# Four-head graph attention: ScalarE instead of SyncE hands gathered chunks over and issues the index and list transfers

## The diff under test

In the four-head layers SyncE issues only the first transfers and then has no loop. ScalarE's loop waits at the head of a block for the next block's list, then for each chunk waits for the gathers, tells VectorE, reads the column and issues the index transfer, and after that waits for the shifted scores and takes the exponential. At the end of a block it issues the list transfer. Lists and indices run one block further ahead of the end than before (a larger `SPARE`), and ScalarE waits for these after the loop. The eight-head layer keeps SyncE's loop.

```diff
--- before.py
+++ after.py
@@ -24,7 +24,7 @@
 SLOTS = 4
 TAIL = 48
 LISTS = 4
-SPARE = ROUNDS * (SLOTS - 1)
+SPARE = ROUNDS * 2 * SLOTS
 MAX_WIN = -(-(N_EDGES + 3 * NT + ROUNDS * (TAIL + 2 * SLOTS)) // WIN)
 MAX_COLS = MAX_WIN * WIN
 MAX_CHUNKS = MAX_COLS // ROUNDS
@@ -943,20 +943,20 @@
             full = eng.snap((cols + (ROUNDS * SLOTS - 1)) // (ROUNDS * SLOTS))
             return full, eng.snap(full + (tail_cols + (TAIL_ROUNDS * SLOTS - 1)) // (TAIL_ROUNDS * SLOTS))
 
+        def load_idx(eng, col, k):
+
+            eng.dma_start(idx[:, k, :], g.neighbours[:, bass.ds(col, ROUNDS)]).then_inc(idx_in[k], 16)
+
+        def col_of(eng, at):
+            return eng.value_load(listed[0:1, bass.ds(at, 1), 1], min_val=0, max_val=MAX_COLS - ROUNDS)
+
+        def load_list(eng, i):
+
+            eng.dma_start(listed[:, bass.ds(i % LISTS * SLOTS, SLOTS), :], g.tile_of[bass.ds(i * SLOTS, SLOTS), :].unsqueeze(0)).then_inc(list_in, 16)
+
         with nc.Block(no_gpsimd_drain=True) as block:
             @block.sync
             def _(sp):
-                def load_idx(col, k):
-
-                    sp.dma_start(idx[:, k, :], g.neighbours[:, bass.ds(col, ROUNDS)]).then_inc(idx_in[k], 16)
-
-                def col_of(at):
-                    return sp.value_load(listed[0:1, bass.ds(at, 1), 1], min_val=0, max_val=MAX_COLS - ROUNDS)
-
-                def load_list(i):
-
-                    sp.dma_start(listed[:, bass.ds(i % LISTS * SLOTS, SLOTS), :], g.tile_of[bass.ds(i * SLOTS, SLOTS), :].unsqueeze(0)).then_inc(list_in, 16)
-
                 def next_block(i, passed):
                     at = sp.snap(i % LISTS * SLOTS)
                     sp.wait_ge(list_in, i * 16 + 16)
@@ -965,22 +965,22 @@
 
                         sp.wait_ge(gathered[k], passed)
                         sp.sem_inc(chunk_ready, 1)
-                        load_idx(col_of(at + k), k)
-
-                    load_list(i + 1)
+                        load_idx(sp, col_of(sp, at + k), k)
+
+                    load_list(sp, i + 1)
 
                 sure = min(SLOTS, (N_EDGES // N_NODES + 1) // ROUNDS)
                 for k in range(sure):
-                    load_idx(k * ROUNDS, k)
-                load_list(0)
-                load_list(1)
+                    load_idx(sp, k * ROUNDS, k)
+                load_list(sp, 0)
+                load_list(sp, 1)
                 if not qk:
                     sp.dma_start(bias_bc[:, :], bias_row.rearrange("(a n) -> a n", a=1).to_broadcast([P, D])).then_inc(bias_in, 16)
                 full, blocks = blocks_of(sp)
                 if sure < SLOTS:
                     sp.wait_ge(list_in, 32)
                 for k in range(sure, SLOTS):
-                    load_idx(col_of(k), k)
+                    load_idx(sp, col_of(sp, k), k)
                 if begin is not None:
                     loads, late, cleared_first, weights_in = begin
                     for dst, src in loads:
@@ -988,15 +988,16 @@
                     sp.wait_ge(vectors_cleared, len(cleared_first))
                     for dst, src in late:
                         sp.dma_start(dst, src).then_inc(weights_in, 16)
-                with sp.Fori(1, full) as i:
-                    next_block(i, i * (16 * ROUNDS))
-                with sp.Fori(full, blocks) as i:
-                    next_block(i, (i + full) * (16 * TAIL_ROUNDS))
-                for k in range(SLOTS):
-                    sp.wait_ge(gathered[k], (blocks + full) * (16 * TAIL_ROUNDS))
-                    sp.sem_inc(chunk_ready, 1)
-                sp.wait_ge(list_in, blocks * 16 + 16)
-                sp.sem_inc(list_seen, 1)
+                if qk:
+                    with sp.Fori(1, full) as i:
+                        next_block(i, i * (16 * ROUNDS))
+                    with sp.Fori(full, blocks) as i:
+                        next_block(i, (i + full) * (16 * TAIL_ROUNDS))
+                    for k in range(SLOTS):
+                        sp.wait_ge(gathered[k], (blocks + full) * (16 * TAIL_ROUNDS))
+                        sp.sem_inc(chunk_ready, 1)
+                    sp.wait_ge(list_in, blocks * 16 + 16)
+                    sp.sem_inc(list_seen, 1)
 
             @block.gpsimd
             def _(pool):
@@ -1180,9 +1181,17 @@
             def _(act):
                 act.sem_inc(act_weighted, SLOTS)
 
-                def weigh_block(i, rounds):
+                def weigh_block(i, rounds, passed):
                     step = ROUNDS // rounds
+                    if not qk:
+                        at = act.snap((i + 1) % LISTS * SLOTS)
+                        act.wait_ge(list_in, i * 16 + 32)
+                        act.sem_inc(list_seen, 1)
                     for k in range(SLOTS):
+                        if not qk:
+                            act.wait_ge(gathered[k], passed)
+                            act.sem_inc(chunk_ready, 1)
+                            load_idx(act, col_of(act, at + k), k)
                         n = act.snap(i * SLOTS + (k + 1))
                         act.wait_ge(shifted, n)
                         act.activation(wv[:, k, 0:ROUNDS + 1:step, :, dh], score[:, k, 0:ROUNDS + 1:step, :], ACT.Exp).then_inc(exped, 1)
@@ -1193,12 +1202,20 @@
                                     last = act.activation(wv[:, k, r, e, 0:dh], rows[:, k, r, v0 + e * dh:v0 + (e + 1) * dh], ACT.Copy,
                                                           scale=wv[:, k, r, e, dh:dh + 1])
                             last.then_inc(act_weighted, 1)
+                    if not qk:
+                        load_list(act, i + 2)
 
                 full, blocks = blocks_of(act)
                 with act.Fori(0, full) as i:
-                    weigh_block(i, ROUNDS)
+                    weigh_block(i, ROUNDS, (i + 1) * (16 * ROUNDS))
                 with act.Fori(full, blocks) as i:
-                    weigh_block(i, TAIL_ROUNDS)
+                    weigh_block(i, TAIL_ROUNDS, (i + 1 + full) * (16 * TAIL_ROUNDS))
+                if not qk:
+                    act.wait_ge(list_in, blocks * 16 + 32)
+                    act.sem_inc(list_seen, 1)
+                    for k in range(SLOTS):
+                        act.wait_ge(idx_in[k], blocks * 16 + 16)
+                        act.sem_inc(list_seen, 1)
                 if not qk:
                     for k in range(groups):
                         act.wait_ge(biased, k + 1)
```

## What the kernel has to compute

```python
def _gat_layer(h_in, W, a_s, a_d, b, src, dst, n):
    h = (h_in @ W).reshape(n, 4, 64)
    alpha_s = jnp.sum(h * a_s, axis=-1)
    alpha_d = jnp.sum(h * a_d, axis=-1)
    e = jax.nn.leaky_relu(alpha_s[src] + alpha_d[dst], 0.2)
    m = jax.ops.segment_max(e, dst, num_segments=n)
    ex = jnp.exp(e - m[dst])
    alpha = ex / jax.ops.segment_sum(ex, dst, num_segments=n)[dst]
    out = jax.ops.segment_sum(h[src] * alpha[:, :, None], dst, num_segments=n)
    return out.reshape(n, 256) + b

x = x + L0_gnn(_layernorm(x), ..., src, dst)      # eight-head attention with q, k and v
x = x + L0_ffn(_layernorm(x)[None], ...)[0]       # two of eight experts
h = gelu(_gat_layer(_layernorm(x), W0, ...))      # self loops added to the edges
h = gelu(_gat_layer(h, W1, ...))
x = x + h
x = x + L1_ffn(_layernorm(x)[None], ...)[0]
```

## Baseline

| what | value |
|---|---|
| time, median of 3 runs | 4207.02 us (4200.21 to 4211.65) |
| the profiled execution's own time | 4205.0 us |
| span of the profile | 4203.4 us |
| PE busy | 2624.2 us, 62% |
| DVE busy | 2289.8 us, 54% |
| ACT busy | 1459.6 us, 35% |
| POOL busy | 1822.5 us, 43% |

### One profiled run, no edit

One profiled execution on the slowest core, in us unless ns is written; L12 is line 12 of the kernel. 1 busy time (PEld: TensorE's weight loads), 2 busy tenths in 40 slices (PEclk: granted clock), 3 DMA queues, 4 the chain that ended last, 5 costly groups with the idle time before them and its releaser, 6 DMA issues. The chain is left out here.

```text
span 4203.4 us, 66031 instructions
## 1 busy us (share of the span) xinstructions
PE 2624.2 (62%) x14736; PEld 1851.9 (44%) x14737; DVE 2289.8 (54%) x6697; ACT 1459.6 (35%) x4330; POOL 1822.5 (43%) x1853
## 2 busy tenths in 40 slices
PE   7679985985455555364999744444446344445489
PEld 4465244621333333154999623333334233333378
DVE  5868986796577777654111234444445444444642
ACT  1037922595576766321444310010102100000144
POOL 0100001112677777520222356667674666666511
PEclk9589967997666666565999867677776667766689
DMA  4073005603666666322222123333332333333300
GB/s 151 15 181 100 0 3 132 177 34 100 161 181 181 177 178 181 104 63 58 76 76 76 55 80 90 89 86 92 89 90 60 87 88 91 90 90 89 68 29 18
DMA packets 257629, 397.69 MB, mean 95 GB/s; under 512 B 100256, under 2 KB 181710, under 8 KB 257302
## 3 DMA queue, kind: packets, MB, share of 16 engines
q0 software_dynamic: 97536, 292.40, 25.3%
q1 hardware_dynamic: 160022, 104.44, 9.3%
HBM read 356.63 MB, written 40.05 MB: 94 GB/s over the span
## 5 line engine op out<-in xcount | busy, mean ns | idle before, releaser
L1017 POOL DMA_INDIRECT gt_rows<-h_rows,gt_idx x912 | 950.6, 1042 | 452.6 <-issue 274.6
L1218 PE MATMUL gt_part<-gt_wv,all_ident 128*128 128x260 f32 x1824 | 676.8, 537 | 752.2 <-DVE gt_wv L1108 479.5
L1218 PEld LDWEIGHTS gt_part<-gt_wv,all_ident 128*128 128x128 f32 x1824 | 466.0, 268 | 962.8 <-DVE gt_wv L1108 550.4
L1218 PE MATMUL att_part<-att_wv,all_ident 128*128 128x264 f32 x912 | 370.5, 577 | 371.0 <-ACT att_wv L1193 173.4
L1017 POOL DMA_INDIRECT att_rows<-kv_rows,att_idx x456 | 495.1, 1086 | 196.9 <-issue 179.4
L1188 ACT ACTIVATE gt_wv<-gt_score 128x20 f32<-128x20 f32 (+1 forms) x240 | 56.7, 236 | 1276.6 <-issue 685.3
L1218 PEld LDWEIGHTS att_part<-att_wv,all_ident 128*128 128x128 f32 x912 | 247.9, 286 | 493.1 <-issue 336.9
L1193 ACT ACTIVATE att_wv<-att_rows,att_wv 128x32 f32<-128x32 f32 x1824 | 409.5, 308 | 113.3 <-issue 60.5
L1108 DVE TENSOR_TENSOR gt_wv<-gt_rows,gt_wv 128x1024 f32<-128x1024 f32 (+1 forms) x240 | 281.9, 1175 | 0.4 <-ACT gt_wv L1188 0.4
L1499 PE MATMUL ex_up<-ex_xe,ex_w 128*128 128x128 f32 x1760 | 207.7, 277 | 11.4 <-DVE ex_xe L1463 11.4
L1079 DVE TENSOR_TENSOR gt_prod<-gt_rows,gat_own 128x16 f32<-128x16 f32 (+1 forms) x240 | 43.0, 179 | 314.2 <-issue 109.4
(11 more groups left out here) (480 smaller groups left out, 5205.6 us busy)
## 6 DMA issues: line engine op xcount, KB each, us to landing
ex_w<-in_W SPq DMA_DIRECT2D x16, 1024.0 KB, 7.5
gt_rows<-h_rows,gt_idx POOLq DMA_INDIRECT x912
ixbs_parts_bc<-key_parts_s SPq DMA_DIRECT2D x14, 1024.0 KB
ixbs_parts_bc<-key_parts_s SPq DMA_DIRECT2D x28, 512.0 KB
ixbd_parts_bc<-key_parts_d SPq DMA_DIRECT2D x14, 1024.0 KB
ixbd_parts_bc<-key_parts_d SPq DMA_DIRECT2D x28, 512.0 KB
att_rows<-kv_rows,att_idx POOLq DMA_INDIRECT x456
y_rows<-ex_y POOLq DMA_DIRECT2D x55, 128.0 KB
```

The source lines that it names most:

```text
L1017: pool.indirect_dma_start(out=rows[:, k, r * ROUNDS // rounds, :], out_offset=None, in_=table, in_offset=bass.IndirectOffsetOnAxis(ap=idx[ ...
L1218: last = pe.matmul(part[:, k, 0:h * av], c.ident[:, :], wv[:, k, r, :, :].rearrange("p h f -> p (h f)"), start=(r == 0), stop=(r == ROUNDS ...
```

## A guess before measuring

GpSimd was taken to bound the four-head gather loops; 0.9 us (0.4 issue, 0.5 list and order) in each of 31 stalls, 28 us, less perhaps a few microseconds from removing SyncE, gave about +25 us: 4232 us, range 4165 to 4300 us.

## Measured

Change in run time: +0.52%.

The changed kernel takes 4219.72 us (median of 27 runs, 4206.07 to 4242.02); the kernel before takes 4198.36 us over its own 27 runs. The ratio is 1.0052, with a 95% interval of 1.0040 to 1.0065: slower by about 21 us, clear of noise.

What follows compares the result with a forecast made beforehand.

Steps and rivals of the forecast that it cites:

- the four-head layers are bound by GpSimd and that nothing leaves its stream: Four-head gather loops: 912 gathers take about 0.95 ms plus 0.26 ms on GpSimd, nothing removed there; other engines mostly have slack.
- SyncE's look-ahead is lost and the order costs: SyncE could hand over chunk k+1 while ScalarE awaited k's scores; now that hand-over stands behind the exponential of k.
- The term of 0.4 us for issuing indices, in each of 31 stalls,: ScalarE's column read, address arithmetic and index transfer lie on the path in a stall: about 0.4 us of issue each.
- The term of 0.5 us for list and order in each stall: List transfer after a block's last exponential, waited for almost at once, plus hand-over order: estimated 0.5 us per stall, 31 stalls.
- In steady state all this hides: Outside stalls, ScalarE's added issues and waits hide under the some 5 us that a chunk of four costs on GpSimd.
- The strongest way to the other side: SyncE's late hand-overs start many of 31 stalls; removing them saves a third of 149.2 us, giving 4157 us; faster 0.27.
- The longer ScalarE loop that stops now and then: A longer ScalarE loop that itself stops now and then would add more on the slow side, 4290 us.

## Afterwards

### Why the prediction was right, and where its terms were not

**The main cause.** In the changed kernel, the first hand-over of every block stands behind ScalarE's own list transfer: 1.24 us to issue it after the last exponential, then the wait until it has landed. At heads of blocks whose gathers had long ended, the next first scores start 2.51 us after the exponential (median; 1.05 us in the kernel before). With the transfer issued behind the first hand-over instead, it is 1.05 us again and the kernel ran at 1.0004 of the kernel before (0.9991 to 1.0018), against 1.0067 (1.0048 to 1.0086) and 1.0052 (1.0040 to 1.0065) in two measurements of the changed kernel. With the issue left in place and only the wait for its landing removed, the ratio was 1.0030 (1.0014 to 1.0045). So in time the landing is about half of the loss and the place of the issue most of the rest. The kernel with the early transfer ran on another chip, beside its own runs of the kernel before, and the changed kernel was not run there.

| kernel | ratio | exponential to first scores, median us | GpSimd's waits for weighted rows and indices, us |
|---|---|---|---|
| before | 1 | 1.05 | 156.2 |
| changed, two profiles | 1.0052 and 1.0067 | 2.51 and 2.45 | 147.2 and 180.4 |
| transfer issued behind the first hand-over | 1.0004 | 1.05 | 163.1 |
| landing not waited for | 1.0030 | 2.25 | 185.8 |
| transfer and wait done twice | 1.0088 | 5.4 | 190.2 |
| ScalarE only hands over | 0.9989 | 1.05 | 170.6 |
| ScalarE only issues | 1.0027 | 1.05 | 180.5 |

The last two columns are each from one execution, and the one with 147.2 us was quicker than all the timed runs of its kernel.

**The total.** The forecast was slower, 4232 us, by about 25 us; the result was 4219.72 us, slower by 21 us than its own runs of the kernel before. Direction and size held, the size in part by luck: terms that were too large and a count that was too small made up for each other.

**That the four-head layers are bound by GpSimd and that nothing leaves its stream** held. A gather takes 1040 to 1052 ns in two profiles of the changed kernel, 1042 ns before, and in the profile with a span 18.1 us longer than before GpSimd's idle time before gathers is 22.5 us greater.

**That SyncE's look-ahead is lost and the order costs** was not borne out. The forecast had the hand-over of a chunk behind the exponential of the one ahead as a cost. With ScalarE handing over in that order and SyncE still issuing every transfer, the kernel ran at 0.9989 (0.9973 to 1.0004). VectorE, which takes chunks in order, begins one only after it has given ScalarE the scores of the last, so only a 0.24 us exponential is added to the hand-over. In that run GpSimd waited 37.5 us for indices that SyncE issued late (2.8 us before) and 20.3 us less for weighted rows, so the order's own cost or gain isn't isolated; that nothing measurable is lost with it is. What was right in this step is that SyncE's own late hand-overs are not worth much. Of 95.2 us that the first scores waited for them in the two layers, only 29.8 us stood in front of chunks whose gathers had long ended. In the changed kernel VectorE's idle time before such chunks, other than a block's first, fell from 62.5 us to 17.4 us, and no gain came of it.

**The term of 0.4 us for issuing indices, in each of 31 stalls,** was put in the wrong place. Each index issue did cost what it cost on SyncE, 344 ns against 333 ns, but it lies behind the hand-over and under some 2.8 us of VectorE's scores. With the list out of the way and the index issues left on ScalarE the loss was 0.04%, inside the noise.

**The term of 0.5 us for list and order in each stall** was the right mechanism, mis-sized and miscounted. It is paid at 58 heads of blocks, not in 31 stalls: VectorE idled in front of the first scores in 58 of 58, against 31 of 58 before. Among heads where the last gather had ended 2 us or more before VectorE came free, it idled at 6 of 33 before and at 31 of 31 after. Such a head is some 1.5 us longer than before (2.51 less 1.05), most of which doesn't reach the end: 21 us over 58 heads is 0.37 us each. The two errors nearly cancelled: 0.9 us times 31 is 28 us, 0.37 us times 58 is 21 us. "In steady state all this hides" was too strong; most of it hides.

**The strongest way to the other side,** that SyncE's own late hand-overs start a third of the stalls and that their end would bring 4157 us (below the forecast's own range, which began at 4165 us), did not occur. GpSimd's waits for weighted rows between 2500 and 3900 us were 149.2 us in 31 stalls before and 131.5 us in 27 or 163.8 us in 34 after. At most there is the 0.11% by which the kernel was faster where ScalarE only hands over, and it isn't clear of zero.

**The longer ScalarE loop that stops now and then,** for which the forecast named 4290 us, exists but is small. Seven of 240 exponentials started over 0.5 us late, 15.8 us together, all in a block's first chunk (10, 15.6 us together, in a second profile); in one, scores were ready at 2683.52 us (start 2683.35, 0.17 us long) and the table load in front of the exponential started only at 2684.47. The Trainium skill says in "Runtime: NRT & Kernel Launch", section "Instruction fetch mechanics", that a taken branch outside the fetched window stalls the engine; no run here isolates that.

On the landing, the Trainium skill's "DMA: Bandwidth & Descriptors", section "Rules for kernel authors", advises: "Issue the DMA early, do compute, wait on its semaphore late". The runs agree: with the same transfer waited for a block later the ratio fell from 1.0067 to 1.0030, and issued early in the block, behind the first hand-over, to 1.0004.

**What stays open.** The kernel before has as much of VectorE waiting before ready chunks as the changed one, 90.3 us (27.8 plus 62.5) against 79.6 us (62.2 plus 17.4), and is yet faster. So the sum of such waits doesn't give the time; why SyncE's late hand-overs cost less than ScalarE's regular ones wasn't isolated. Nor does the waiting at heads settle one execution: it is 62.2 us in the changed kernel's profile with a span of 4200.1 us, whose two layers took no longer than before, and 65.8 us in the one with 4221.5 us. Taking the wait for the landing away shortened the median head only from 2.45 to 2.25 us, mostly it took the long ones (6 of 29 over 3 us, then 1 of 30), and yet was worth half of the loss. With SyncE handing over and ScalarE issuing, 1.0027 (1.0015 to 1.0039) remained, though the hand-overs were on time; its first exponentials were late by 47.7 us in all, but so were those of the kernel with the early list, by 44.6 us, and that one lost nothing. And doubling the list transfer in series brought the scores 2.9 us later at the median head but only 10.1 us in all, with overlapping intervals, where 60 to 190 us had been expected for a place on the path; so the price per microsecond at a block's head isn't a constant that these runs fix.

### What to carry to other kernels

When a compute engine takes over transfers from an otherwise idle one, look for the transfer that it both issues and waits for in front of a signal that others need. The number of transfers matters less than which of them stands ahead of that signal. Issue it right behind the signal, or wait a turn later. And read the cost at each turn of the loop, not only in the stalls that the trace already shows; with slots in flight only a fraction of each delay reaches the end, here 0.37 of some 1.5 us.

### What was not expected of the hardware

The same list transfer has a median issue time of 700 ns from SyncE and 1240 ns from ScalarE, while the 2 KB index transfer takes 333 and 344 ns. Behind the first hand-over and index transfer of a block, in place of the last exponential, it was 1233 ns on ScalarE. A second list transfer, issued once the first had landed, took 678 ns there:

```profile
L1209 ACTq DMA_DIRECT2D gt_listed<-tile_of_d x58: 13/678/700, 2540.0 to 3973.3; - x58
```

So neither the engine alone nor the exponential in front makes it long; what does wasn't tried.

Two chips differed by 0.9% on the same kernel before, 4234.14 and 4195.96 us, more than the whole effect, so each comparison needs its own runs of the kernel before.
